# Dense part of an attention and mixture-of-experts layer: rows transposed one tile sooner, the output product in parts of three tiles and one, x transposed inside the value product

## The chip, the core and the metric

One Trainium2 chip, one core. The metric is device time in microseconds (us), the median of several executions; lower is better. TensorE (PE) multiplies, VectorE (DVE), ScalarE (ACT) and GpSimd (POOL) do the rest, the sync engine (SP) issues most DMAs. Matmuls write to PSUM, of which the kernel uses three pairs of banks in turn (`ring`) and one more pair (`scr`).

## The reference

4096 tokens (2 sequences of 2048) with 256 features go through a layer of two halves. All data are float32.

```python
x = x + attn(layernorm(x))     # qkv = rms(b) @ w_qkv.T; q, k, v; q = rms(q); k = rms(k); w = exp(k)
                               # y = sigmoid(q) * cumsum(w*v) / (cumsum(w) + 1e-6); u, g = split(y @ w_swiglu.T)
                               # attn = b + (u * silu(g)) @ w_out.T
x = x + ffn(layernorm(x))      # 16 experts, top 4 of a softmax router, hidden width 176; a shared expert of 704
                               # with a sigmoid gate; the weighted expert outputs are added to the shared one
```

## The kernel before

The work has a dense part (0 to some 740 us) and an expert part behind it. The dense part takes the tokens in 8 chunks of 512, four tiles of 128 rows each. Each float32 product is made of three matmuls of a rounded upper part and a lower part (`_hi`, `_lo`; `three()`), so every operand is split first: ScalarE or VectorE writes the upper part, VectorE or GpSimd the lower.

A software pipeline runs over the chunks in turns: `pre`, `first`, six turns `steady` in a hardware loop, `tail`, `last`. A turn works on three chunks at once: the shared expert and the router of the chunk before (`turn.shared`), the output half of attention of its own chunk (`turn.front`), and the projections of the next (`turn.next`). Each engine walks through its own program written out by hand, and the engines wait for each other on semaphores; a `Signal` counts the events of one semaphore in a fixed order. Nothing reorders instructions, so what stands ahead on an engine is done first.

What TensorE does in a steady turn, in `turn_` of the tensor block: transposes of the normalized rows `xn2` ("x"); the shared expert's up products `G5`, `G0` to `G4` and down products `D0`, `D1`; the first products of the front, `S0` to `S3` (12 matmuls of 512 columns each), with `counts()` of the router between; transposes of `bnorm` ("b"); the projections k and q from `feat_hi`, `feat_lo`; `S4` to `S7`; the column sums "stat"; the output products `W0` and `W1` for two tiles each (48 matmuls of 256 columns each); the value product v. Every one of these fills a bank pair, in the order of the list `FILLS`; `bank_pair()` waits until the fill three places ahead has been read.

VectorE: `split_lo(turn, "x")` at the turn's start writes the upper and lower part of x (four operations), attention and the shared products follow; `product()` multiplies each S or G by its gate; the router's steps run between the products (`ROUTING`: `route_rank`, `route_slots`, `route_odds` behind S0, S2 and S3), `route_shares` behind `split_lo(turn, "b")`. `result(w)` adds the output product to the residual and takes mean and variance, `rows_normed(w)` makes xn2 once GpSimd has raised the variance to the power -0.5. The cumulative sums of w (`scans`, four of them) have `rows_normed(0)` between their halves.

GpSimd makes the lower parts of the hidden tiles (`lower`), the powers, and issues the 16 indirect DMAs of a turn that scatter token rows into the experts' lists (`scatter`): 2 between the lower parts, 4 ahead of the first power, 3 ahead of the second, 7 behind.

The sync engine loads `xin` for the next chunk once the residual `res` has been made, stores `sum_a` and `sum_b`, and in the turn `first` copies the expert weights into rows (`weight_rows()`, seven DMAs from HBM to HBM).

Of the kernel before, what the change touches and what calls it, by code (L numbers as in the profile page):

```python
# [138 lines left out]
FRONT_A = 4  # L139
FILLS = ["x", *SHARED_UP, "D0", "D1", *FRONT_UP[:FRONT_A], "b", "k", "q", *FRONT_UP[FRONT_A:], "stat", "W0", "W1", "v"]  # L140
# [4 lines left out]
def build(nc, x, w1, w_up, w_down, out, xn2_rows, acc, ids, picked):  # L145
# [4 lines left out]
    with ctx:  # L150
# [120 lines left out]
        pair_full = Signal(sem("pair_full"), [*FRONT_UP, "W0", "W1"], ["x", *SHARED_UP, "D0", "D1"],  # L271
# [3 lines left out]
        pair_done = Signal(sem("pair_done"), [*FRONT_UP, "W0", "W1"], ["x", *SHARED_UP], ["b"],  # L275
                           order=[e for e in FILLS if e not in ("stat", "D0", "D1", "k", "q", "v")])
        norm1 = Signal(sem("norm1"), (), (), ["stats", "aggr", "ve", "u0", "u1", "ue", "scale", "b"])
        norm2 = Signal(sem("norm2"), [f"{e}{w}" for w in range(2) for e in ("stats", "aggr", "ve", "xn2_")])
# [6 lines left out]
        x_top = Signal(sem("x_top"), (), ["hi0", "lo0", "hi1"])  # L285
# [119 lines left out]
        def _(sp):  # L405
# [29 lines left out]
            def turn_(turn):  # L435
# [35 lines left out]
                if turn.kind == "first":  # L471
                    sp.dma_start(sum_a[TOKENS:TOKENS + P, :], padrow[:, 0:D]).then_inc(zero_out, 16)
                    weight_rows()
                    sp.dma_start(listed[E * SPAN:LISTED, :].rearrange("(e p) d -> p e d", p=P),
                                 padrow[:, :].unsqueeze(1).to_broadcast([P, E, XW])).then_inc(pad_out, 16)
# [30 lines left out]
        def _(pe):  # L506
# [30 lines left out]
            def down(turn, events, w0, hidden, late):  # L537
# [3 lines left out]
                for fs in (range(n - late), range(n - late, n)):  # L541
                    for event, first in events:
                        if fs[0] == 0:
                            pair[event] = bank_pair(turn, event)
                        for h, t in enumerate((first, first + 1)):
                            for i in fs:
                                f = int(hidden[i][1:])
                                if t == 0:

                                    pe.wait_ge(*hid_low.at(turn, hidden[i]))  # L550
                                mm = three(ring[:, pair[event], h, 0:D],
                                           (hid_hi[:, f, t * P:(t + 1) * P], hid_lo[:, f, t * P:(t + 1) * P]),
                                           (whi_c(w0 + f * D, D), wlo_c(w0 + f * D, D)), i == 0, i == n - 1)
# [3 lines left out]
            def turn_columns(turn, event, rows, ready):  # L557
                s = bank_pair(turn, event)
                for w in range(2):
                    pe.wait_ge(*ready[w])  # L560
                    for k in range(KD):
                        for t in range(2 * w, 2 * w + 2):
                            mm = pe.transpose(ring[:, s, k, t * P:(t + 1) * P], rows[:, t, k * P:(k + 1) * P], ident[:, :])
# [5 lines left out]
            def turn_(turn):  # L569
                def shared_up(*which):  # L570
                    for i in which:
                        f = int(SHARED_UP[i][1:])
                        proj(turn, SHARED_UP[i], (SG0 + SIP + f * P, SG0 + f * P), 2 * SIP, feat_hi, feat_lo)

                def shared_up_with_router():

                    f, s = ST - 1, bank_pair(turn, SHARED_UP[0])
                    for k in range(KD):
                        pe.wait_ge(*(pair_done.at(turn, "x") if k else x_top.at(turn, "lo0")))
                        for h, c in enumerate((SG0 + SIP + f * P, SG0 + f * P)):  # L580
                            mm = three(ring[:, s, h, :], (whi_c(c + k * 2 * SIP, P), wlo_c(c + k * 2 * SIP, P)),
                                       (feat_hi[:, k, :], feat_lo[:, k, :]), k == 0, k == KD - 1)
# [24 lines left out]
                if turn.shared:  # L607
                    turn_columns(turn, "x", xn2, [norm2.before(turn, f"xn2_{w}") for w in range(2)])
                if turn.shared:
# [16 lines left out]
                    down(turn, (("D0", 0), ("D1", 2)), SD0, SHARED_UP, late=2)  # L626
# [8 lines left out]
                if turn.next:  # L635

                    turn_columns(turn, "b", bnorm, [norm1.at(turn, "b")] * 2)
# [5 lines left out]
                if turn.front:  # L643
                    front_up(*range(FRONT_A, FT))
# [110 lines left out]
        def _(act):  # L755
# [41 lines left out]
            def turn_(turn):  # L797
# [77 lines left out]
                if turn.next:  # L875
                    turned(turn, "b")

# [24 lines left out]
                if turn.front:  # L902
                    hidden(turn, FRONT_UP[FRONT_A:], between, log_table)
# [72 lines left out]
        def _(dve):  # L976
# [12 lines left out]
            def split_lo(turn, event):  # L989
                if event == "x":  # L990

                    dve.wait_ge(*pair_full.at(turn, "x"))
                    for k in range(KD):
                        V.tensor_copy(feat_hi[:, k, :], ring[:, slot_of(turn, "x"), k, :]).then_inc(*x_top.did(turn, f"hi{k}"))
                        dve.wait_ge(*x_top.at(turn, f"hi{k}"))
                        V.tensor_tensor(feat_lo[:, k, :], ring[:, slot_of(turn, "x"), k, :], feat_hi[:, k, :].bitcast(F32),
# [207 lines left out]
            ROUTING = [(route_rank,), (), (route_slots,), (route_odds,)]  # L1204

            def turn_(turn):
# [10 lines left out]
                if turn.shared:  # L1217
                    split_lo(turn, "x")
# [29 lines left out]

                def result(w):

                    dve.wait_ge(*pair_full.at(turn, f"W{w}"))
                    V.tensor_tensor(x1[:, 2 * w:2 * w + 2, :], res[:, 2 * w:2 * w + 2, :],
                                    ring[:, slot_of(turn, f"W{w}"), :, 0:D], ALU.add).then_inc(*pair_done.did(turn, f"W{w}"))
                    dve.wait_ge(*pair_done.at(turn, f"W{w}"))
                    for t in range(2 * w, 2 * w + 2):
# [3 lines left out]
                    for t in range(2 * w, 2 * w + 2):  # L1259
# [3 lines left out]
                    V.tensor_scalar(sc2[:, 0, 2 * w:2 * w + 2], mv2[:, 2 * w:2 * w + 2, 1], LN_EPS, None, ALU.add  # L1263
                                    ).then_inc(*norm2.did(turn, f"ve{w}"))

                def rows_normed(w):
                    dve.wait_ge(*pows.at(turn, ("n2a", "n2b")[w]))
                    for t in range(2 * w, 2 * w + 2):
# [42 lines left out]
                if turn.front:  # L1311
                    for f in range(FRONT_A):
# [6 lines left out]
                        if turn.kind == "first" and f + 3 < len(PIECES):  # L1319
                            lower_weights([f + 3])  # L1320
# [7 lines left out]
                if turn.front and turn.shared:  # L1328
                    route_shares(turn)
                if turn.next:  # L1330
# [261 lines left out]
```

## Time and profile before

| | |
|---|---|
| time, median of 3 runs | 1122.97 us (1122.78 to 1123.37) |
| profiled execution, its own time | 1129.45 us |
| its span, first to last instruction | 1127.7 us |
| mean granted TensorE clock | 0.912 |
| TensorE busy | 912.7 us (81%) |
| VectorE busy | 712.8 us (63%) |
| GpSimd busy | 559.4 us (50%) |
| ScalarE busy | 511.9 us (45%) |

Busy times are sums over the whole span and say little about one stage. A row of the order of time gives start and duration in us, and in brackets how long the engine was idle before it and what released it. A granted clock of 1.00 is 2.4 GHz, 0.50 is 1.2 GHz, and a value between is a mean over both.

### The profile page before, as it was taken

What the parts mean: (1) busy time and instruction counts of PE and PEld (TensorE: products, weight loads), DVE (VectorE), ACT (ScalarE), POOL (GpSimd) and SP (SyncE); (2) the same over time, 40 slices, a digit from 0 to 9 for tenths busy, and PEclk for the clock granted to TensorE, in tenths of its full rate; (3) what the DMA queues carried; (4) which work ended last, traced back from release to release, by engine and by line L of the source; (5) the groups of instructions that cost most, each with busy time, mean ns of one, the idle gap of its engine ahead of it and who ended that gap; (6) DMA issues with size and microseconds to landing.
All of it is one profiled execution on the core that took longest, in us unless ns stands there. A gap on an engine that the chain in (4) does not pass through costs nothing.

```text
span 1127.7 us, 20769 instructions
## 1 busy us (share of the span) xinstructions
PE 912.7 (81%) x5376; PEld 812.0 (72%) x5377; DVE 712.8 (63%) x1802; ACT 511.9 (45%) x1087; POOL 559.4 (50%) x463
## 2 busy tenths in 40 slices
PE   3279948898898899889889897727999999999930
PEld 2168836786787787778778786516999989999930
DVE  4755734684783883783883863775776767767723
ACT  3545414444445345345345331544655556656520
POOL 2042212733733743643634637382776767777740
PEclk9689968998999999898999998867999999999975
DMA  6000950210210210210210204394877777777759
GB/s 246 19 1 14 315 170 1 103 37 5 97 37 10 92 37 16 87 37 16 87 37 21 82 19 174 136 334 104 131 133 128 130 129 125 133 125 130 120 126 363
DMA packets 78480, 115.78 MB, mean 103 GB/s; under 512 B 8784, under 2 KB 66256, under 8 KB 78064
## 3 DMA queue, kind: packets, MB, share of 16 engines
q1 hardware_dynamic: 50368, 73.28, 20.2%
q0 software_dynamic: 26928, 37.90, 18.9%
q10 hardware_dynamic: 1152, 4.19, 0.9%
q8 instruction: 17, 0.28, 0.1%
q14 instruction: 15, 0.12, 0.0%
HBM read 59.51 MB, written 65.27 MB: 111 GB/s over the span
## 4 chain that ended last, share of the span: by engine, by line
PE 33%; issue 32%; POOL 23%; DMA 6%; DVE 2%; ACT 2%; SPq 1%; POOLq 0%; DVEq 0%; ACTq 0%
PE ring L511 20%; POOL listed L1521 11%; POOL hid_lo L1463 10%; PE scr L511 5%; PE ring L671 2%; DMA part<-sum_b 2%; PE ring L688 1%; PE scr L703 1%; PE scr L704 1%; DMA sum_a<-ysb,put_now 1%; PE ring L689 1%; DMA listed<-xrow,slot_u 1%; POOL sc L1489 1%; SPq L500 1%; DMA wraw<-w 1%
## 5 line engine op out<-in xcount | busy, mean ns | idle before, releaser
L1463 POOL TENSOR_TENSOR hid_lo<-hid,hid_hi 128x512 fp32r<-128x512 f32 x112 | 151.3, 1351 | 280.5 <-ACT hid_hi L773 280.0
L511 PE MATMUL ring<-feat_hi,whi 128*128 128x512 f32 x288 | 130.2, 452 | 57.0 <-DVE feat_lo L1000 37.2
L1521 POOL DMA_INDIRECT listed<-xrow,slot_u x128 | 143.6, 1122 | 37.1 <-issue 36.8
L1533 POOL DMA_INDIRECT sum_a<-ysb,put_now x72 | 112.3, 1560 | 78.3 <-ACT ysb L941 49.1
L1047 DVE TENSOR_TENSOR hid<-gate,ring 128x512 f32<-128x512 f32 x112 | 76.0, 679 | 97.9 <-ACT gate L780 94.9
L780 ACT ACTIVATE gate<-ring 128x512 f32<-128x512 f32 x112 | 67.2, 600 | 144.8 <-PE ring L511 144.6
L511 PE MATMUL ring<-whi,hid_hi 128*128 128x256 f32 x448 | 126.9, 283 | 1.7 <-POOL hid_lo L1463 1.7
L511 PE MATMUL ring<-whi,hid_lo 128*128 128x256 f32 x448 | 126.7, 283 | 0.0
L511 PE MATMUL ring<-wlo,hid_hi 128*128 128x256 f32 x448 | 126.7, 283 | 0.0
L1533 POOL DMA_INDIRECT sum_b<-ysb,put_now x72 | 112.1, 1556 | 27.5 <-DMA sum_b<-ysb,put_now 16.0
L511 PE MATMUL ring<-feat_lo,whi 128*128 128x512 f32 x288 | 124.8, 433 | 0.0
L511 PE MATMUL ring<-feat_hi,wlo 128*128 128x512 f32 x288 | 124.0, 431 | 0.0
L511 PE MATMUL ring<-y_hi,whi 128*128 128x512 f32 x256 | 102.4, 400 | 19.1 <-issue 19.1
L511 PEld LDWEIGHTS ring<-feat_hi,whi 128*128 128x128 f32 x288 | 62.4, 217 | 75.4 <-DVE feat_lo L1000 36.3
L511 PE MATMUL ring<-ew_hi,xt_hi 128*128 x288 | 100.5, 349 | 8.5 <-issue 8.5
L511 PE MATMUL ring<-y_lo,whi 128*128 128x512 f32 x256 | 101.4, 396 | 0.0
L511 PE MATMUL ring<-y_hi,wlo 128*128 128x512 f32 x256 | 101.1, 395 | 0.0
L511 PE MATMUL ring<-ew_hi,xt_lo 128*128 x288 | 94.1, 327 | 0.0
L511 PE MATMUL ring<-ew_lo,xt_hi 128*128 x288 | 93.9, 326 | 0.0
L511 PEld LDWEIGHTS ring<-whi,hid_hi 128*128 128x128 f32 x448 | 85.9, 192 | 2.7 <-POOL hid_lo L1463 2.1
L773 ACT CAST hid_hi<-hid 128x512 fp32r<-128x512 f32 x112 | 68.6, 613 | 40.2 <-DVE hid L1047 40.2
L511 PEld LDWEIGHTS ring<-wlo,hid_hi 128*128 128x128 f32 x448 | 85.9, 192 | 0.7
(207 smaller groups left out, 2272.0 us busy)
## 6 DMA issues: line engine op xcount, KB each, us to landing
xg<-listed SPq DMA_DIRECT2D x144, 144.0 KB
eraw<-w_rows SPq DMA_DIRECT2D x16, 608.0 KB, 9.8
w_rows<-w_up SPq DMA_DIRECT2D x1, 5632.0 KB, 22.4
xin<-x SPq DMA_DIRECT2D x8, 512.0 KB, 3.5
sum_b<-x SPq DMA_DIRECT2D x8, 512.0 KB, 3.2
sum_a<-xn SPq DMA_DIRECT2D x8, 512.0 KB, 2.9
part<-sum_a SPq DMA_DIRECT2D x8, 512.0 KB, 12.6
part<-sum_b SPq DMA_DIRECT2D x8, 512.0 KB, 14.1
```

The lines of the kernel that those rows point to most:

```text
L500: sp.dma_start(part[:, n, i, :], s[0:TOKENS, :].rearrange("(p i n) d -> i p (n d)", p=P, i=JOIN)[i]).then_inc(part_in[i], 16)
L511: mm = pe.matmul(out, lhs[a], rhs[b], start=first and n == 0, stop=last and n == 2)
L671: mm = pe.transpose(ring[:, 0, b, k * P:(k + 1) * P], xg[:, at, k * P:(k + 1) * P], ident[:, :])
L688: pe.transpose(ring[:, 2, b, 0:P], eh[:, b, 0:P], ident[:, :])
L689: mm = pe.transpose(ring[0:TWICE, 2, b, P:2 * P], eh[:, b, P:P + TWICE], ident[:, :])
L703: pe.matmul(scr[:, b, 0:D], ht_hi[0:TWICE, b, P:2 * P], ew_hi[0:TWICE, to], start=False, stop=False)
L773: nc.scalar.copy(hid_hi[:, f, :], hid[:, every.index(event) % 2, :]).then_inc(*hid_top.did(turn, event))
L780: nc.scalar.activation(gate[:, i % 2, :], ring[:, slot_of(turn, event), 1, :], ACT.Silu).then_inc(*silu.did(turn, event))
L1047: V.tensor_tensor(hid[:, i % 2, :], gate[:, i % 2, :], ring[:, slot_of(turn, event), 0, :], ALU.mult).then_inc(*pair_done.did(turn, event))
L1463: G.tensor_tensor(hid_lo[:, f, :], hid[:, silu.events[turn.kind].index(event) % 2, :], hid_hi[:, f, :].bitcast(F32), ALU.subtract).then_in ...
L1521: G.indirect_dma_start(out=listed, out_offset=bass.IndirectOffsetOnAxis(ap=slot_u[:, i:i + 1], axis=0), in_=xrow[:, i % TT, :], in_offset= ...
L1533: G.indirect_dma_start(out=sums[j % SUMS], out_offset=bass.IndirectOffsetOnAxis(ap=put_now[:, at:at + 1], axis=0), in_=ysb[:, j, :], in_of ...
```

## The change

- `FRONT_A` becomes 3 and `FRONT_B` is 4: b is transposed behind S2, and S3 follows it, ahead of k and q. On VectorE the split of b comes behind S2's product and `route_slots`; `route_odds` and S3's product follow it.
- `PARTS` cuts the output product into `W0` of three tiles and `W1` of one. In `W0` the three tiles lie side by side over the two banks of the pair.
- The transposes of x move from the start of the next turn to the end of this one, between the two halves of v. Their parts go into `y_hi`, `y_lo` instead of `feat_hi`, `feat_lo`, as v still reads the latter; the shared products read `y_hi`, `y_lo`.
- On VectorE the four scans of w come ahead of `result(0)`, both results ahead of both `rows_normed`, and the split of x stands at the end of the turn.
- On GpSimd all seven scatters come ahead of both powers.
- In the turn `first`, three weight splits on VectorE (`lower_weights`) come later, and on the sync engine a padding store, `weight_rows()` and the lists' padding come right behind the load of `xin`.

```diff
-FRONT_A = 4
-FILLS = ["x", *SHARED_UP, "D0", "D1", *FRONT_UP[:FRONT_A], "b", "k", "q", *FRONT_UP[FRONT_A:], "stat", "W0", "W1", "v"]
+FRONT_A, FRONT_B = 3, 4
+FILLS = [*SHARED_UP, "D0", "D1", *FRONT_UP[:FRONT_A], "b", *FRONT_UP[FRONT_A:FRONT_B], "k", "q", *FRONT_UP[FRONT_B:],
+         "stat", "W0", "W1", "x", "v"]
+PARTS = [range(0, 3), range(3, TT)]
...
+                if turn.kind == "first":
+                    sp.dma_start(sum_a[TOKENS:TOKENS + P, :], padrow[:, 0:D]).then_inc(zero_out, 16)
+                    weight_rows()
+                    sp.dma_start(listed[E * SPAN:LISTED, :].rearrange("(e p) d -> p e d", p=P),
+                                 padrow[:, :].unsqueeze(1).to_broadcast([P, E, XW])).then_inc(pad_out, 16)
...
-                    down(turn, (("W0", 0),), WO0, FRONT_UP, late=1)
-                    down(turn, (("W1", 2),), WO0, FRONT_UP, late=1)
+                    for w, tiles in enumerate(PARTS):
+                        down(turn, ((f"W{w}", tiles),), WO0, FRONT_UP, late=1, apart_by=D)
+
+                def values(h, s):
+
+                    for k in range(KD):
+                        at = QKV0 + 2 * D + h * P + k * 3 * D
+                        mm = three(ring[:, s, h, :], (whi_c(at, P), wlo_c(at, P)), (feat_hi[:, k, :], feat_lo[:, k, :]),
+                                   k == 0, k == KD - 1)
+                    return mm
                 if turn.next:
-                    proj(turn, "v", (QKV0 + 2 * D, QKV0 + 2 * D + P), 3 * D, feat_hi, feat_lo)
+                    v_pair = bank_pair(turn, "v")
+                    values(0, v_pair)
+                if turn.front:
+                    turn_columns(turn, "x", xn2, [norm2.at(turn, f"xn2_{w}") for w in range(len(PARTS))])
+                if turn.next:
+                    values(1, v_pair).then_inc(*pair_full.did(turn, "v"))
...
-            ROUTING = [(route_rank,), (), (route_slots,), (route_odds,)]
+            ROUTING = [(route_rank,), (), (route_slots,)]
...
                 if turn.next:
                     split_lo(turn, "b")
                 if turn.front and turn.shared:
+                    route_odds(turn)
+                if turn.front:
+                    for f in range(FRONT_A, FRONT_B):
+                        product(turn, f"S{f}")
+                if turn.front and turn.shared:
                     route_shares(turn)
+                if turn.kind == "first":
+                    lower_weights([3])
...
-                        scatter(2, 6)
+                        scatter(2, 9)
```

VectorE in a steady turn, around the split of b (`feat_lo<-ring,feat_hi`): the rows from the last step of `route_slots` (`slot_u`) on. `hid<-gate,ring` is the product of S3, the `rt` rows are `route_odds`. First before, then the change.

```order
L1119 CAST slot_u<-slot_f 128x16
L1036 REGISTER_ALU
L1047 TENSOR_TENSOR hid<-gate,ring 128x512
L1123 REGISTER_ALU
L1124 SCALAR_TENSOR_TENSOR rt<-odds,rt 128x64
L1126 TENSOR_SCALAR rt<-odds 128x64
L1062 REGISTER_ALU
L1127 RECIPROCAL rt<-rt 128x64
L1062 REGISTER_ALU
L1128 TENSOR_TENSOR rt<-rt 128x64
L1062 REGISTER_ALU
L1000 TENSOR_TENSOR feat_lo<-ring,feat_hi 128x1024
```

```order
L1141 CAST slot_u<-slot_f 128x16
L1022 TENSOR_TENSOR feat_lo<-ring,feat_hi 128x1024
L1145 REGISTER_ALU
L1146 SCALAR_TENSOR_TENSOR rt<-odds,rt 128x64
L1148 TENSOR_SCALAR rt<-odds 128x64
L1084 REGISTER_ALU
L1149 RECIPROCAL rt<-rt 128x64
L1084 REGISTER_ALU
L1150 TENSOR_TENSOR rt<-rt 128x64
L1084 REGISTER_ALU
L1058 REGISTER_ALU
L1069 TENSOR_TENSOR hid<-gate,ring 128x512
```

The split has moved ahead of `route_odds` and of the product of S3.

VectorE at the end of a steady turn, from the scaling of q on (`qsb<-qsb,bnorm`). `wsum` rows are scans, `x`, `st`, `mv` and `sc` rows are `result`, `xn` rows `rows_normed`. First before, with the rows of the second `result` left out, then the change, to the first row of the split of x.

```order
L1341 TENSOR_TENSOR qsb<-qsb,bnorm 128x1024
...
L1252 TENSOR_TENSOR x<-res,ring 128x512
L1256 BN_STATS st<-x 128x6 x2
...
L1263 TENSOR_SCALAR sc<-mv 128x2
...
L1233 SCALAR_TENSOR_TENSOR wsum<-ones_row,wend,ksb 128x256 x2
L1267 REGISTER_ALU
L1269 TENSOR_SCALAR xn<-x,mv,sc 128x256 x2
L1233 SCALAR_TENSOR_TENSOR wsum<-ones_row,wend,ksb 128x256 x2
```

```order
L1373 TENSOR_TENSOR qsb<-qsb,bnorm 128x1024
...
L1253 SCALAR_TENSOR_TENSOR wsum<-ones_row,wend,ksb 128x256 x4
...
L1276 TENSOR_TENSOR x<-res,ring 128x768
L1281 BN_STATS st<-x 128x6 x3
...
L1276 TENSOR_TENSOR x<-res,ring 128x256
...
L1288 TENSOR_SCALAR sc<-mv 128x1
...
L1294 TENSOR_SCALAR xn<-x,mv,sc 128x256 x3
...
L1294 TENSOR_SCALAR xn<-x,mv,sc 128x256
L1014 REGISTER_ALU
L1016 CAST y_hi<-ring 128x512
```

All four scans stand ahead of the first `result` now, and no xn row stands between them.

The sync engine's DMAs from the first turn's load of `xin` to that of the first steady turn. First before, then the change.

```order
L440 DMA xin<-x 128x4x256
L469 DMA sum_b<-x 128x4x256
L472 DMA sum_a<-padrow 128x256
L426 DMA w_rows<-w_up 2048x704
L427 DMA w_rows<-w_down 16x88x256
...
L474 DMA listed<-padrow 128x16x288
...
L440 DMA xin<-x 128x4x256
```

```order
L442 DMA xin<-x 128x4x256
L446 DMA sum_a<-padrow 128x256
L428 DMA w_rows<-w_up 2048x704
L429 DMA w_rows<-w_down 16x88x256
...
L448 DMA listed<-padrow 128x16x288
L477 DMA sum_b<-x 128x4x256
...
L442 DMA xin<-x 128x4x256
```

The store of `sum_b`, which waits for the end of the turn, now stands behind the copies instead of ahead of them.

## Rows read from the trace of the kernel before

**Rows 1.** Waits of TensorE, 0 to 740 us: total, times, longest.

```profile
PE ring L511 <- DVE feat_lo L1000: 37.2, 8, 7.1
...
PE ring L563 <- DVE xn L1269: 18.9, 8, 3.4
PE scr L592 <- DVE selb L1087: 16.0, 2, 15.5
...
PE ring L511 <- DVE hid L1047: 7.5, 2, 5.7
```

**Rows 2.** TensorE in order of time, second steady turn: start, duration.

```profile
243.65 0.40 PE L511 MATMUL ring<-y_hi,whi 128*128 128x512 f32 x1
...
260.47 0.79 PE L511 MATMUL ring<-feat_hi,whi 128*128 128x512 f32 x1 [4.61 <-DVE feat_lo L1000]
...
279.80 0.28 PE L511 MATMUL ring<-whi,hid_hi 128*128 128x256 f32 x1
...
294.05 0.60 PE L563 MATMUL ring<-ident,xn 128*128 128x128 f32 x4
...
299.06 0.80 PE L511 MATMUL ring<-feat_hi,whi 128*128 128x512 f32 x1 [1.51 <-DVE feat_lo L996]
```

**Rows 3.** Busy time by stretch; the number after POOL's is the granted clock.

```profile
77.10:83.10 6.00, 5.96 (x20) 4.79 (x21) 0.35 (x1) 1.41 (x2) 0.00 (x0) 0.73 0.00 0
...
591.90:597.90 6.00, 6.00 (x19) 4.75 (x20) 0.99 (x5) 1.41 (x2) 0.00 (x0) 0.72 0.00 0
...
299.10:305.10 6.00, 6.00 (x20) 4.86 (x21) 3.65 (x5) 1.18 (x2) 4.50 (x5) 0.74 0.29 103
...
712.40:715.40 3.00, 3.00 (x12) 2.17 (x12) 2.84 (x8) 2.93 (x5) 1.30 (x1) 1.00 0.00 0
```

**Rows 4.** TensorE in order of time: first matmul of `W0`, two turns.

```profile
96.02 0.28 PE L511 MATMUL ring<-whi,hid_hi 128*128 128x256 f32 x1
...
197.14 0.28 PE L511 MATMUL ring<-whi,hid_hi 128*128 128x256 f32 x1
```

**Rows 5.** Sync engine's DMA issues in order of time.

```profile
44.15 0.38 SPq L440 DMA_DIRECT2D xin<-x  x1
...
111.72 0.97 SPq L426 DMA_DIRECT2D w_rows<-w_up  x1
...
143.34 6.44 SPq L440 DMA_DIRECT2D xin<-x  x1
```

**Rows 6.** VectorE in order of time, first steady turn.

```profile
157.20 1.41 DVE L1008 BATCH_NORM_STATS2 st<-xin 128x6 f32<-128x256 f32 x4 [17.93 <-DMA xin<-x]
```

**Rows 7.** VectorE in order of time, around the split of b.

```profile
253.87 1.20 DVE L1112 TENSOR_TENSOR rt<-rt,nth 128x256 f32<-128x256 f32 x1
...
256.11 0.17 DVE L1119 CAST slot_u<-slot_f 128x16 uint32<-128x16 f32 x1
...
259.11 1.23 DVE L1000 TENSOR_TENSOR feat_lo<-ring,feat_hi 128x1024 fp32r<-128x1024 f32 x1
```

**Rows 8.** VectorE in order of time, end of the second steady turn.

```profile
286.49 1.22 DVE L1341 TENSOR_TENSOR qsb<-qsb,bnorm 128x1024 f32<-128x1024 f32 x1
...
291.62 1.39 DVE L1233 TENSOR_TENSOR_SCAN wsum<-ones_row,wend,ksb 128x256 f32<-128x256 f32 x2
...
293.15 0.69 DVE L1252 TENSOR_TENSOR x<-res,ring 128x512 f32<-128x512 f32 x1
...
296.02 0.82 DVE L1269 TENSOR_SCALAR xn<-x,mv,sc 128x256 f32<-128x256 f32 x2 [0.84 <-POOL sc L1489]
```

**Rows 9.** ScalarE in order of time, first turn.

```profile
68.40 1.50 ACT L760 CAST whi<-wraw 128x1536 fp32r<-128x1536 f32 x1
```

**Rows 10.** TensorE in order of time, k of the first turn.

```profile
77.14 0.79 PE L511 MATMUL ring<-feat_hi,whi 128*128 128x512 f32 x1 [7.12 <-DVE feat_lo L1000]
```

**Rows 11.** GpSimd in order of time, scatters.

```profile
284.21 0.99 POOL L1521 DMA_INDIRECT listed<-xrow,slot_u  x1 [0.16 <-issue]
```

**Rows 12.** Costliest groups of the page: busy us, mean ns, idle before.

```profile
L1521 POOL DMA_INDIRECT listed<-xrow,slot_u x128 | 143.6, 1122 | 37.1 <-issue 36.8
```

More of the change, by code:

```diff
@@ L535, in proj, with down @@
                 mm.then_inc(*pair_full.did(turn, event))
-            def down(turn, events, w0, hidden, late):
+            def down(turn, events, w0, hidden, late, apart_by):
                 n, pair = len(hidden), {}
                 for fs in (range(n - late), range(n - late, n)):
-                    for event, first in events:
+                    for event, tiles in events:
                         if fs[0] == 0:
                             pair[event] = bank_pair(turn, event)
-                        for h, t in enumerate((first, first + 1)):
+                        for t in tiles:
+                            h, at = divmod((t - tiles[0]) * apart_by, CHUNK)
                             for i in fs:
@@ L625, in turn_ @@
                         shared_up(5)
-                    down(turn, (("D0", 0), ("D1", 2)), SD0, SHARED_UP, late=2)
+                    down(turn, (("D0", range(0, 2)), ("D1", range(2, TT))), SD0, SHARED_UP, late=2, apart_by=CHUNK)
                 if turn.front:
@@ L643, in turn_ @@
                 if turn.front:
[L644 removed]
+                    front_up(*range(FRONT_B, FT))
                 if turn.next:
@@ L876, in turn_ @@
                     turned(turn, "b")
+                if turn.front:
+                    hidden(turn, FRONT_UP[FRONT_A:FRONT_B], between)
+                if turn.next:
                     def take(part, to):
@@ L902, in turn_ @@
                 if turn.front:
-                    hidden(turn, FRONT_UP[FRONT_A:], between, log_table)
+                    hidden(turn, FRONT_UP[FRONT_B:], between, log_table)
                 else:
@@ L1335, in turn_ @@
                 if turn.front:
-                    for f in range(FRONT_A, FT):
+                    for f in range(FRONT_B, FT):
                         product(turn, f"S{f}")
+                        if turn.kind == "first" and f < FRONT_B + 2:
+                            lower_weights([f])
                 if turn.next:
@@ L1342, in turn_ @@
                                         ALU.mult).then_inc(*mid.did(turn, part + "r"))
+                if turn.next:
+                    if turn.front:
+                        dve.wait_ge(*mid.at(turn, "kvend"))
+                    dve.wait_ge(*rms_done.at(turn, "w"))
+                    scans(wsum, ksb, wend, "wsum", lambda: None)
                 if turn.front:
@@ L1347, in turn_ @@
                     dve.wait_ge(*res_done.at(turn, "res"))
-                    result(0)
-                if turn.next:
-                    if turn.front:
-                        dve.wait_ge(*mid.at(turn, "kvend"))
-                    dve.wait_ge(*rms_done.at(turn, "w"))
-                def early_rows():
-                    if turn.front:
-                        if turn.kind != "first":
-                            dve.wait_ge(acc_out, (turn.t + 1) * 16 if turn.kind == "steady" else (CHUNKS - 1) * 16)
-                            dve.wait_ge(*pair_full.at(turn, "x"))
-                        rows_normed(0)
-                if turn.next:
-                    scans(wsum, ksb, wend, "wsum", early_rows)
-                else:
-                    early_rows()
-                if turn.front:
-                    result(1)
-                    rows_normed(1)
+                    for w in range(len(PARTS)):
+                        result(w)
+                    if turn.kind != "first":
+                        dve.wait_ge(acc_out, (turn.t + 1) * 16 if turn.kind == "steady" else (CHUNKS - 1) * 16)
+                        dve.wait_ge(*pair_full.before(turn, "x"))
+                    for w in range(len(PARTS)):
+                        rows_normed(w)
+                    split_lo(turn, "x")
             steps(dve, turn_)
```

63 lines of the change are left out of this document (29 added, 34 removed).

## Prediction

> **What bounds the kernel now.** I read the waits of TensorE first. Over the dense part (0 to 740 us) the engine stops for few things [rows 1]: the low half of the normalized rows b (`feat_lo`, 37.2 us in 8 stops), the normalized rows xn for the next tile product (18.9 us in 8), and once, for 15.5 us, the routing mask `selb`. Then its order of time for one steady turn [rows 2]: the turn's `S0` starts at 243.65, the projection k at 260.47 after a 4.61 us stop, the output product `W0` at 279.80; the transposes of x start at 294.05, and the first shared product at 299.06, after stops of some 2.3 us for xn (18.9 over 8 [rows 1]) and 1.51 us for `feat_lo`. Outside these stops TensorE runs without a gap, so what is saved on it in a turn is saved on the whole dense part. A stop costs twice: the granted clock falls to half, the lower of its two levels, and stays there for a few us after the restart. Six us after the k restart have a mean clock of 0.73 in the first of seven turns and 0.72 in the last, 0.66 over the seven, so 6 x 0.34 = 2.0 us of work are lost; after the x stops it is 0.74, or 1.56 us [rows 3].
>
> The turns are of very unequal length. From `W0` to `W0` the first steady turn takes 197.14 - 96.02 = 101.12 us [rows 4], the next 279.80 - 197.14 = 82.66. The difference, 18.46, is the `selb` stop and the slow clock behind it. Its cause is on the DMA queue [rows 5]: the sync engine is busy from 111.72 with copying expert weights (`w_rows`), reaches the load of `xin` at 143.34 only, and VectorE, ready at 157.20 - 17.93 = 139.27, gets its tile at 157.20 [rows 6].
>
> **The change part by part.** *Expert copies earlier.* The diff also moves `weight_rows()` and two padding stores, from behind the first turn's `sum_b` store to right behind its load of `xin` at 44.15 [rows 5]. The sync queue's 31.6 us of issue (111.72 to 143.34) would run from 44.5 to some 76, and the transfers, 45.5 us by the time `xin` took to get through, to about 90. The `sum_b` store that now stands behind them went out just ahead of 111.72, so it loses nothing. The next `xin` load then meets a free queue, VectorE does not stop, and the first steady turn costs what the second does: **18.4 us** off. If the tile still came late, 0.
>
> *b one tile sooner, steady turns.* Before, TensorE does S0 to S3, transposes b, and waits. Now it transposes b after S2, and S3 lies over the split of b. The split on VectorE still stands behind S2's product and `route_slots`, which ends at 256.28 [rows 7]; what falls out from ahead of it is S3's product and `route_odds` (256.32 to 259.11). So the split runs 256.3 to 257.5 instead of 259.11 to 260.34, and k starts at 257.65 instead of 260.47: 2.8 us. TensorE's own work ends at 255.86 (260.47 - 4.61) as before, so a stop of 1.8 us remains in place of 4.61. Does the clock fall in it? In the last turn TensorE stops once for 7.5 - 5.7 = 1.8 us [rows 1], and the 3 us behind that run at clock 1.00 [rows 3]. Hence I give the 2.0 us back as well: 4.8 us a turn, **29.0** in six steady turns; if it falls, 17.0. The product of S3 now waits behind the split and `route_odds`, some 3.4 us later than it did; its bank is needed only by S4, 5.5 us after k starts, and its hidden tile by W. `route_shares` and the sums of squares stay ahead of need.
>
> `route_slots` holds one 256-column operation that takes 1.20 us beside GpSimd's `hid_lo` [rows 7], against 0.41 a tile for the 256-column xn rows (0.82 for two) [rows 8]. The Trainium skill (SBUF — State Buffer, section Who interferes with whom) says that VectorE operations with two SBUF inputs, or in a two-port mode, and GpSimd instructions reading SBUF exclude one another for a whole instruction. By it the 1.20 stays, as the `hid_lo` of S1 is where it was; and the new order sets GpSimd's second power right beside the three xn rows, where one must wait for the other: that would be 0.7 us a turn, 4.9 in all, off the x part below, and 1069. In this trace the two xn rows take 0.82 with GpSimd at work beside them, so I put no such delay into the sum.
>
> *b in the first turn.* Three weight splits (`wlo`) leave the products S0 to S2 and come after b. ScalarE is then the last: its third weight cast, 68.40 for 1.50 us [rows 9], then the hidden tile of S2 and the top half of b, some 0.6 and 1.0, then the split 1.23: k at 72.9 instead of 77.14 [rows 10], 4.2 us, and 6 x 0.27 = 1.6 of clock: **5.8**; without the clock 4.2. The splits sit between S4 and S6 now; the last must be done by `W0`, which leaves about 1 us.
>
> *The end of the turn.* Times from the start of `W0`; 96 matmuls of W and 12 of v fill 14.25 us [rows 2], 0.12 and 0.23 each. New order on VectorE: scale q (ends 287.71, so 7.9), four scans of 0.7 (two take 1.39 [rows 8]) and a copy: 10.9. Then `result` of three tiles: for two it takes from 293.15 to where VectorE waits for the power, 296.02 - 0.84 = 295.18: 2.03; by the parts that grow I estimate 2.75 for three and 1.35 for one: 13.65 and 15.0. GpSimd now issues seven scatters before the first power instead of four: the first starts at 284.21, 4.4 [rows 11], and one costs (143.6 + 37.1) / 128 = 1.41 [rows 12], so 14.3; the two powers (about 0.85 each, the gap 295.18 to 296.02) end at 15.2 and 16.0. The xn rows of three tiles end at 16.4, of the last at 16.8, the transposes at 17.2. TensorE: W ends at 11.5; v's first half needs `W0`'s bank, freed by the add at 11.9, so it runs to 13.4; then a pause until 16.4 and the transposes. The second half of v (1.4) covers nearly all of the split (1.5): the first shared product can start at 18.7, instead of 19.26. Two shared tiles (24 matmuls) later it was 19.26 + 5.5 + 1.56 = 26.3. Now, if the clock falls in the pause (some 3.8 us between products): 17.2 + 1.4 + 5.5 + 1.6 = 25.7, a gain of 0.6. If not: 18.7 + 5.5 = 24.2, 2.1. The pause is nearer to the old one (from 294.05 to 299.06 with no products, 5.0) than to 1.8, so mostly the former: 0.8 a turn over seven turns, **5.6**. Should scatters or powers take 1 us more, it is nothing. VectorE's attention chain starts where it did: the split ends at 20.2 now, 20.5 before. In the tail turn the scatters, not TensorE, set when the last turn goes on; I count 0.
>
> Sum: 18.4 + 29.0 + 5.8 + 5.6 = 58.8. The profiled execution took 1129.45 (span 1127.7), 0.6% over the median of 1122.97; its own time would be 1070.7, and a median 1122.97 - 58.8 = **1064**.
>
> **Rivals.** (a) The clock falls in the 1.8 us stop too, since the transposes of b lie close ahead: 7 x 2.0 lost, 1078. For it: each longer stop has that result; against it the row at 1.00. (b) The end of the turn gives nothing or costs 0.8, by the powers' place behind three more scatters, by the second power and the xn rows holding each other up (0.85 us in each of seven turns), or by v waiting for its bank: 1070 to 1075. For it: three more things stand ahead of xn than before; against it: each has a price in a row, and they are in the chain above. (c) The tile of the first steady turn stays late for another reason: 1082. Against it: only one such stop in the trace. (d) The clock holds in the pause inside v: 7 x 1.3 more, 1055. (e) Slower than before: the 45 us of expert copies, now in flight beside the first turn, hold up that turn's own `xin`, which before had the queue to itself. Landing at 90, behind them, it moves b (transposed at about 67) by some 30 us, and the sum is still 28 faster; it decides only if the copies hold the queue until about 120, 76 us instead of 45. `xin` is issued ahead of them, which speaks against it. (f) The compiler's order leaves the split behind `route_odds`: the order above shows it ahead.
>
> **How the numbers follow.** My forecast (1056 to 1072) has 0.64; (a) 0.10, (b) beyond that range 0.08, (c) 0.05, (d) 0.10, (e) 0.02, no effect 0.01. The range 1052 to 1080 takes in (a), (b) and (d) with some room and leaves out (c), (e) and two of them together. A change under 0.2% (2.2 us) is about what a measurement of this kernel cannot tell from none: faster 0.97, same 0.01, slower 0.02.
>
> **What would show it.** Right: no `selb` stop near 163 and `W0` to `W0` of the first steady turn like the others, near 77; a stop of 1.8 us before k at clock 1.00; a stop inside v of about 3 us, and the `feat_lo` stop for the shared product gone. Wrong: a low clock behind k (a), a longer pause inside v with the powers late on GpSimd (b), a DMA wait on VectorE in the first or second turn (c, e).

## The result, and the profile after

The changed kernel takes 1077.18 us (median of 4, 1074.70 to 1078.61) against 1123.17 for the kernel before on the same chip: ratio 0.958, 95% interval 0.955 to 0.961, 46.0 us faster; 58.8 were forecast. The profiled execution of the changed kernel took 1074.70 us (span 1072.9).

The waits of TensorE over the dense part, in the columns of [rows 1]:

```profile
PE ring L568 <- DVE xn L1294: 21.2, 8, 3.8
PE ring L514 <- DVE feat_lo L1022: 20.9, 8, 2.7
...
PE ring L514 <- DVE y_lo L1018: 1.6, 1, 1.6
...
PE scr L597 <- DVE selb L1109: 0.5, 1, 0.5
```

The 15.5 us stop for `selb` is gone. The stops ahead of k fell from 37.2 us to 20.9, none over 2.7. The stop for the low half of x at the head of a turn is left only once, in the last turn. TensorE in order of time gives the places, with `W0` of the first two turns first [rows 4], then the second steady turn [rows 2]:

```profile
91.31 0.28 PE L514 MATMUL ring<-whi,hid_hi 128*128 128x256 f32 x1
...
170.34 0.28 PE L514 MATMUL ring<-whi,hid_hi 128*128 128x256 f32 x1
...
214.89 0.40 PE L514 MATMUL ring<-y_hi,whi 128*128 128x512 f32 x1
...
229.76 0.72 PE L514 MATMUL ring<-feat_hi,whi 128*128 128x512 f32 x1 [2.63 <-DVE feat_lo L1022]
...
248.72 0.28 PE L514 MATMUL ring<-whi,hid_hi 128*128 128x256 f32 x1
...
264.76 1.09 PE L568 MATMUL ring<-ident,xn 128*128 128x128 f32 x8 [2.46 <-DVE xn L1294]
...
267.36 0.50 PE L514 MATMUL ring<-y_hi,whi 128*128 128x512 f32 x1
```

From `W0` to `W0` it is 79.03 us and then 78.38, instead of 101.12 and 82.66. k starts 14.87 us behind `S0`, not 16.82; forecast was 14.0, with a stop of 1.80 and not 2.63. The granted clock is the number after GpSimd's in the next view, the six microseconds behind the restart of k and behind the transposes of x in that turn [rows 3]:

```profile
229.76:235.76 6.00, 6.00 (x19) 4.81 (x20) 2.65 (x11) 1.98 (x3) 1.31 (x1) 0.72 0.00 0
...
265.61:271.61 6.00, 5.87 (x27) 4.51 (x26) 4.94 (x6) 2.16 (x3) 4.78 (x5) 1.00 0.30 107
```

So in this turn the clock fell where the forecast had it hold, and held where the forecast mostly had it fall. VectorE and, below it, GpSimd around the split of b [rows 7], and VectorE at the end of the turn [rows 8]:

```profile
225.11 1.20 DVE L1134 TENSOR_TENSOR rt<-rt,nth 128x256 f32<-128x256 f32 x1
226.34 1.40 DVE L1136 TENSOR_TENSOR rt<-rt 128x256 f32<-128x256 f32 x1
...
228.41 1.22 DVE L1022 TENSOR_TENSOR feat_lo<-ring,feat_hi 128x1024 fp32r<-128x1024 f32 x1
...
256.63 2.68 DVE L1253 TENSOR_TENSOR_SCAN wsum<-ones_row,wend,ksb 128x256 f32<-128x256 f32 x4
...
259.63 0.95 DVE L1276 TENSOR_TENSOR x<-res,ring 128x768 f32<-128x768 f32 x1
...
263.65 1.38 DVE L1294 TENSOR_SCALAR xn<-x,mv,sc 128x256 f32<-128x256 f32 x4
```

```profile
224.72 2.75 POOL L1489 TENSOR_TENSOR hid_lo<-hid,hid_hi 128x512 fp32r<-128x512 f32 x2 [1.67 <-ACT hid_hi L792]
...
262.67 1.75 POOL L1516 TENSOR_TENSOR sc<-sc,power 128x3 f32<-128x3 f32 x2
```

The second of the two wide routing operations, L1136, takes 1.40 us; before the change it is L1114 and takes 0.42 us in each steady turn, between GpSimd's lower halves of S1 and S2:

```profile
253.48 1.31 POOL L1463 TENSOR_TENSOR hid_lo<-hid,hid_hi 128x512 fp32r<-128x512 f32 x1 [1.65 <-ACT hid_hi L773]
255.10 0.42 DVE L1114 TENSOR_TENSOR rt<-rt 128x256 f32<-128x256 f32 x1
256.20 1.27 POOL L1463 TENSOR_TENSOR hid_lo<-hid,hid_hi 128x512 fp32r<-128x512 f32 x1 [1.41 <-ACT hid_hi L773]
```

Now the two lower halves run back to back, 224.72 to 227.47, across both operations. On ScalarE the upper half of S2 comes right behind its product (224.89), where before it stood behind the gate of S3 (255.02) and came at 255.51. The row [rows 7] of the first operation showed what GpSimd's half beside it costs, and the prediction left the second at its old time.

On the sync queue the expert copies begin at 45.15, and the next load of x goes out at 127.16 instead of 143.34 [rows 5]:

```profile
44.18 0.38 SPq L442 DMA_DIRECT2D xin<-x  x1
...
45.15 0.64 SPq L428 DMA_DIRECT2D w_rows<-w_up  x1
...
127.16 0.40 SPq L442 DMA_DIRECT2D xin<-x  x1
```

### The profile page after: what moved, and what is told of

Read it like the earlier page. It is cut to its first block, busy times and chain, and to the rows that moved or that the text cites. A ratio compares the mean times of both kernels' runs of the same rounds, so it can differ in the third digit from the quotient of the medians.

```text
span 1072.9 us, 20764 instructions
## 1 busy us (share of the span) xinstructions
PE 899.7 (84%) x5376; PEld 801.0 (75%) x5377; DVE 711.2 (66%) x1802; ACT 512.6 (48%) x1087; POOL 554.6 (52%) x463
## 4 chain that ended last, share of the span: by engine, by line
PE 65%; DVE 10%; issue 9%; DMA 6%; POOL 4%; ACT 4%; SPq 1%; DVEq 0%; POOLq 0%; ACTq 0%
PE ring L514 50%; PE scr L514 5%; POOL listed L1545 3%; PE ring L690 3%; DMA part<-sum_b 2%; PE ring L707 2%; PE scr L722 1%; PE scr L723 1%; DVE wsum L1253 1%; DMA sum_a<-ysb,put_now 1%; PE ring L708 1%; PE ring L568 1%; POOL hid_lo L1489 1%; DMA listed<-xrow,slot_u 1%; ACT hid_hi L792 1%
## 5 line engine op out<-in xcount | busy, mean ns | idle before, releaser
L514 PE MATMUL ring<-y_hi,whi 128*128 128x512 f32 x448 | 179.8, 401 | 26.8 <-issue 19.5
L514 PE MATMUL ring<-y_lo,whi 128*128 128x512 f32 x448 | 176.7, 394 | 0.0
L514 PE MATMUL ring<-y_hi,wlo 128*128 128x512 f32 x448 | 176.3, 394 | 0.0
L1545 POOL DMA_INDIRECT listed<-xrow,slot_u x128 | 139.1, 1087 | 37.7 <-issue 37.2
L514 PEld LDWEIGHTS ring<-y_hi,whi 128*128 128x128 f32 x448 | 85.6, 191 | 47.5 <-issue 22.1
L514 PEld LDWEIGHTS ring<-y_hi,wlo 128*128 128x128 f32 x448 | 85.2, 190 | 18.4
L514 PEld LDWEIGHTS ring<-y_lo,whi 128*128 128x128 f32 x448 | 85.4, 191 | 16.5
L976 ACT ACTIVATE eg<-ring 128x176 f32<-128x176 f32 x144 | 45.9, 319 | 87.6 <-PE ring L514 87.6
## 6 DMA issues: line engine op xcount, KB each, us to landing
part<-sum_b SPq DMA_DIRECT2D x8, 512.0 KB, 13.7
```

The costliest lines, as they stand in the source:

```text
L514: mm = pe.matmul(out, lhs[a], rhs[b], start=first and n == 0, stop=last and n == 2)
L976: nc.scalar.activation(eg[:, b, :], ring[:, 1, b, 0:EI], ACT.Silu).then_inc(silu_done[j], 1)
L1545: G.indirect_dma_start(out=listed, out_offset=bass.IndirectOffsetOnAxis(ap=slot_u[:, i:i + 1], axis=0), in_=xrow[:, i % TT, :], in_offset= ...
```

## Experiments

Three theories had to be told apart for the 12.8 us that are missing. T1: the copies are worth less than 18.4. T2: b is worth less, by a longer stop and the fallen clock (rival a). T3: the end of the turn is worth less (rival b). The first three kernels take the change apart, the others test the stop and the clock by themselves. Each was timed in 4 executions beside 7 of the kernel before on the same chip (4 for the changed kernel); the two repeats are one execution each. The clock columns are read from one profiled execution of each kernel. They count, over seven turns, the six-microsecond stretches with a mean granted clock under 0.95, and give the work lost in them, the sum of 6 x (1 - clock). The eighth stretch behind x, in the `tail` turn, is slow in every kernel (0.50 to 0.74) and is left out.

| kernel | us (range) | before, us | ratio, 95% | clock behind k: turns, us lost | behind x |
|---|---|---|---|---|---|
| before | 1123.17 (1122.78 to 1127.27) | | | 7, 14.2 | 7, 12.4 |
| copies only | 1111.22 (1109.50 to 1112.11) | 1123.81 | 0.9876 (0.9852 to 0.9900) | 7, 13.4 | 7, 14.0 |
| copies and b | 1081.57 (1076.98 to 1083.67) | 1123.81 | 0.9603 (0.9570 to 0.9636) | 0, 0 | 7, 12.2 |
| copies and x | 1103.57 (1101.45 to 1105.56) | 1123.81 | 0.9812 (0.9785 to 0.9839) | 7, 16.7 | 7, 5.8 |
| all: the changed kernel | 1077.18 (1074.70 to 1078.61) | 1123.17 | 0.9580 (0.9550 to 0.9611) | 7, 11.6 | 3, 2.2 |
| filler ahead of k | 1068.55 (1067.10 to 1069.87) | 1123.81 | 0.9505 (0.9483 to 0.9527) | 0, 0 | 4, 6.0 |
| split first | 1055.69 (1054.57 to 1056.56) | 1125.09 | 0.9383 (0.9358 to 0.9408) | 0, 0 | 3, 2.0 |
| no stop | 1054.76 (1053.88 to 1057.09) | 1125.09 | 0.9378 (0.9351 to 0.9405) | 0, 0 | 7, 8.3 |
| no stop, filler in the pause | 1047.13 (1046.31 to 1048.25) | 1125.54 | 0.9312 (0.9292 to 0.9332) | 0, 0 | 0, 0 |
| x sooner | 1060.59 (1060.05 to 1061.49) | 1125.54 | 0.9431 (0.9412 to 0.9451) | 1, 1.7 | 0, 0 |
| no stop and x sooner | 1040.92 (1039.94 to 1042.57) | 1125.09 | 0.9248 (0.9224 to 0.9271) | 0, 0 | 0, 0 |

### The copies alone

The kernel before with the five lines of the sync engine moved:

```
+                if turn.kind == "first":
+                    sp.dma_start(sum_a[TOKENS:TOKENS + P, :], ...
+                    weight_rows()
...
                 def store_acc():
```

> The kernel before with the expert copies moved behind the first turn's load of x on SyncE's queue, nothing else. The prediction's term: the first steady turn is late by 18.4 us only because its x is late, so 18.4 us less than before, about 1105 us, and W0 to W0 from the first to the second turn near 82.7 us, as in the turns behind it. Rival c (the tile is late for another reason): within 3 us of before. Rival e (the copies now hold up a load of x that sets the end): slower than before by up to 10 us. The trace of the changed kernel (79.03 us there against 101.12) speaks for the first.

It is 12.6 us faster by the medians (13.9 by the ratio, 11.2 to 16.6), not 18.4. In its profile `W0` starts at

```profile
95.48 0.28 PE L512 MATMUL ring<-whi,hid_hi 128*128 128x256 f32 x1
...
179.70 0.28 PE L512 MATMUL ring<-whi,hid_hi 128*128 128x256 f32 x1
```

84.22 us apart, and 82.37 to the next: the long turn is gone. Rivals c and e fall with that. The 1.9 us that are left are about what that turn loses more by its clock, 0.50 behind x and 0.57 behind k against 0.72 and 0.72 in the next, or 2.2 us. Against the first profile of before (span 1127.7) its span of 1110.0 is 17.7 shorter, so the stretch was read rightly, yet the medians differ by 12.6. Hence the second profile of before:

> The kernel before, unchanged, profiled a second time. Moving the expert copies alone took 17.7 us off the profiled span and 12.6 us off the median, and the first profiled execution of before lies 6.5 us over its median. If its wait for x in the first steady turn differs from one execution to the next, this execution is nearer 1123 us and that wait is some 6 us shorter than 15.5 us on TensorE (17.93 on VectorE), the other turns the same. If a profile as such lengthens the wait: about 1129 us and 15.5 us again. If the excess lay elsewhere: about 1123 us with the same 15.5 us.

It took 1125.90 us. The same stop on TensorE, and the same wait on VectorE, in that execution:

```profile
160.12 0.25 PE L592 MATMUL scr<-selb,earlier 128*128 128x80 bf16 x1 [11.51 <-DVE selb L1087]
```

```profile
154.10 1.41 DVE L1008 BATCH_NORM_STATS2 st<-xin 128x6 f32<-128x256 f32 x4 [13.97 <-DMA xin<-x]
```

11.51 us against 15.49, 13.97 against 17.93 [rows 6]; the span is 3.6 us shorter. From `W0` to `W0` this first steady turn takes 97.93 us and the next 82.30:

```profile
95.42 0.28 PE L511 MATMUL ring<-whi,hid_hi 128*128 128x256 f32 x1
...
193.35 0.28 PE L511 MATMUL ring<-whi,hid_hi 128*128 128x256 f32 x1
```

So the turn is 15.6 us longer than the next here, and 18.5 in the first profile. The wait for x behind the copies differs from one execution to the next, and the first profile had caught a long one. T1 holds: 97.93 less the 84.22 that the turn takes with the copies moved is 13.7, within the measured interval; the 18.4 came from a single reading of a wait that varies, and took the turn to become quite as short as the next.

### b alone, and the end of the turn alone

Both contain the moved copies. The one has the order of the tiles and of VectorE's routing from the diff, and keeps x and the parts of W as before; the other sets

```
-FRONT_A, FRONT_B = 3, 4
+FRONT_A, FRONT_B = 4, 4
```

and puts `route_odds` and the weight splits back to where they were.

> The changed kernel without its edits at the end of a turn: expert copies moved, b transposed one tile sooner, while x is transposed at the head of the next turn and W0 and W1 are two tiles each, as before. The prediction's terms: 18.4 + 29.0 + 5.8 = 53.2 us less than before, 1070 us. The reading of the changed kernel's trace: TensorE's stop ahead of k shrinks from 4.61 us to 2.63 and not to 1.8, and the granted clock falls behind it all the same, so b gives about 2.0 us in each of 6 turns and 4.8 in the first: 18.4 + 16.8 = 35 us less, 1088 us.

> The changed kernel with b transposed behind four tiles again: expert copies moved, W0 and W1 of three tiles and one, x transposed between the halves of v. The prediction's terms: 18.4 + 5.6 = 24 us less than before, 1099 us. Its rival d (the clock holds in the pause inside v): about 33 us less, 1090 us. The reading of the changed kernel's trace (2.06 us less from W0 to the logits in each of 7 turns, and some 3 us in the last turn): 36 us less, 1087 us. The stop ahead of k should be 4.6 us again.

b adds 29.65 us to the copies, far more than the 16.8 that I read from the changed kernel's trace, and less than the 34.8 forecast. The stops ahead of k sum to 20.9 us, as in the changed kernel, against 37.4 with the copies alone: 16.5 us, where the forecast's stops come to 21.0. And the clock holds behind each of the seven in the table, stops of 2.57 to 2.65 us. The two stretches of the second steady turn, k above and x below:

```profile
231.02:237.02 6.00, 6.00 (x26) 4.99 (x27) 3.06 (x11) 2.78 (x4) 1.32 (x1) 1.00 0.00 0
...
267.65:273.65 6.00, 6.00 (x20) 4.89 (x21) 3.73 (x5) 1.18 (x2) 4.54 (x5) 0.75 0.29 105
```

13.4 us of clock came back, the forecast's 13.6. So of T2 only the longer stop is a loss: 0.8 us in six turns. The end of the turn, alone, adds 7.65 us to the copies, and 4.4 on top of b; the forecast was 5.6. The 7.65 is clear of noise. The 4.4 is not, as the times with b alone spread over 6.7 us and overlap with those of the changed kernel, so whether the end of the turn is worth 1.2 us less (T3) stays open. My expectation of 36 us from the changed kernel's trace missed too, to the other side (20.2 measured): I had read that trace as if the place where the clock falls belonged to an edit. With b alone the clock falls behind x in all seven turns, with both edits behind k instead, and the lost work is 12.2 and 13.8 us in all. The second profile of the changed kernel was to show whether that is a matter of chance:

> The changed kernel, unchanged, profiled a second time. In its first profile the granted clock falls behind the 2.63 us stop ahead of k in 7 of 7 turns and hardly in the pause inside v; in the kernel without the edits at the end of a turn it is the other way about, 0 of 7 behind a 2.61 us stop ahead of k. If which stop the clock falls in hangs on the order of the work, the same 7 of 7 are to be seen again. If it differs from one execution to the next, some turns now fall inside v, with about the same time. About 1077 us either way.

It took 1073.88 us. Six of seven turns fall behind k (10.0 us lost), two behind x (1.4): nearly the same, but the first turn's k now runs at 1.00, and one of the two falls behind x is in another turn than before. So where the clock falls goes mostly with the kernel, and in single turns with the execution. The Trainium skill (TensorE: Matmul & The Clock Gate, section What's actually happening) says that the chip judges the engine's activity on a schedule that does not start over with a kernel, so that the same kernel loses different amounts from run to run; these two profiles agree, with 13.8 us lost in one and 11.4 in the other.

### Is the stop what the clock falls for?

Ten matmuls whose product nobody reads stand in the stop ahead of k:

```
+                    if turn.front:
+                        for n in range(10):
+                            pe.matmul(scr[:, 0, :], whi_c(QKV0, P), y_hi[:, 0, :], start=True, stop=True)
                     pe.wait_ge(*pair_done.at(turn, "b"))
```

> The changed kernel with ten matmuls added on TensorE between the tile S3 and the wait ahead of k, in the seven turns that have that stop; their product is read by nobody. At 0.235 us each they fill 2.35 of the 2.63 us stop. If the idle stop is what the granted clock falls for, the slow 3.0 to 3.5 us behind each restart go, which is worth half of them: about 1.6 us in 7 turns, 11 us less than the changed kernel, 1066 us. If the clock falls for another reason (the transposes of b, or the kind of work behind the stop): no less than the changed kernel, 1077 us. If the added work delays k: up to 3 us more.

8.6 us less than the changed kernel, of 11 expected. Behind k, the second row, the clock is 1.00 in seven of seven turns, but behind x it now falls in four, as in the first row and not in the third:

```profile
184.26:190.26 6.00, 6.00 (x22) 4.78 (x21) 4.99 (x6) 1.02 (x1) 4.78 (x5) 0.72 0.30 108
...
227.77:233.77 6.00, 6.00 (x26) 4.98 (x27) 3.05 (x10) 2.77 (x4) 1.32 (x1) 1.00 0.00 0
...
262.04:268.04 6.00, 5.88 (x28) 4.52 (x27) 4.94 (x6) 2.16 (x3) 4.78 (x5) 1.00 0.30 108
```

11.6 us come back at k and 3.8 are lost at x. In this kernel the idle stop is what the clock falls for behind k, not the transposes of b, which are all there. The stop is not enough by itself, as with b alone the clock held behind the same stop.

### The stop itself

```
-            ROUTING = [(route_rank,), (), (route_slots,)]
+            ROUTING = [(route_rank,), (), ()]
...
                 if turn.front and turn.shared:
+                    route_slots(turn)
                     route_odds(turn)
```

> The changed kernel with the split of b on VectorE ahead of the four operations that fill the slots, instead of behind them. If the stop ahead of k is 2.63 us and not 1.8 because of those four operations (two of them 1.20 and 1.40 us beside GpSimd's work), the split starts when the upper half is there (226.42 in the turn of 229.76) and k restarts 2.0 us sooner, with a stop of about 0.6: 7 x 2.0 = 14 us less than the changed kernel, 1063 us, and 11 us more, 1052 us, if the clock then falls at neither stop of a turn. If it falls in one stop of each turn whichever is left: 1063 us, with the slow stretch inside v. Rival (another wait then holds k, as the upper half on ScalarE): within 3 us of 1077 us.

21.5 us less than the changed kernel, against its own before 23.4: nearly the larger figure. VectorE in the second steady turn, and k on TensorE:

```profile
221.49 1.23 DVE L1022 TENSOR_TENSOR feat_lo<-ring,feat_hi 128x1024 fp32r<-128x1024 f32 x1 [1.60 <-ACT feat_hi L811]
...
222.97 0.42 DVE L1134 TENSOR_TENSOR rt<-rt,nth 128x256 f32<-128x256 f32 x1
223.42 0.43 DVE L1136 TENSOR_TENSOR rt<-rt 128x256 f32<-128x256 f32 x1
```

```profile
222.85 0.49 PE L514 MATMUL ring<-feat_hi,whi 128*128 128x512 f32 x1 [0.67 <-DVE feat_lo L1022]
```

The split waits for its upper half only, the stop is 0.67 us (in the six steady turns; the first turn has none of this routing and keeps its 2.60), and both wide operations take 0.42 where GpSimd has no lower half beside them. The Trainium skill (SBUF — State Buffer, section Who interferes with whom) lets a VectorE operation with two SBUF inputs and a GpSimd instruction that reads SBUF run only one after the other; the rows agree (1.40 against 0.43). The prediction had looked for this rule's price in the xn rows, where it did not come: the four rows take 1.38 us, less than twice the 0.82 of two before [rows 8].

The remaining 0.67 goes with a change on ScalarE, the upper half of b ahead of that of S2:

```
-                    hidden(turn, FRONT_UP[:FRONT_A], between)
-                if turn.next:
+                    hidden(turn, FRONT_UP[:FRONT_A], between, (lambda: turned(turn, "b")) if turn.next else None)
+                elif turn.next:
                     turned(turn, "b")
```

> As the kernel with the split ahead of the slots, and on ScalarE the upper half of b ahead of the upper half of the tile S2. The upper half can then start at 224.6 and the split end at 226.9, ahead of the end of S3 at 227.1: no stop ahead of k, 7 x 2.63 = 18 us less than the changed kernel, 1059 us; 11 us more, 1048 us, if the clock falls nowhere in a turn. Rival (the lower half of S2, now 1 us later on GpSimd, holds up something else): between 1063 and 1077 us.

TensorE runs into k without a stop in the steady turns, which is 4.6 us less idle, and yet the time is 0.9 us shorter only, which the ranges cannot tell from none. The gain went to the clock: behind x it now falls in all seven turns, 8.3 us lost where the kernel with the short stop lost 2.0, as in

```profile
257.41:263.41 6.00, 6.00 (x24) 4.93 (x23) 4.94 (x6) 1.66 (x3) 4.78 (x5) 0.83 0.27 98
```

### The pause inside v

Eight matmuls, unread as well, between v's first half and the transposes of x:

```
                     values(0, v_pair)
+                    if turn.front:
+                        for n in range(8):
+                            pe.matmul(scr[:, 0, :], whi_c(QKV0, P), feat_hi[:, 0, :], start=True, stop=True)
```

> The kernel without the stop ahead of k (1054.8 us), with eight matmuls added on TensorE in the pause inside v, between its first half and the transposes of x; their product is read by nobody. They fill 1.88 of the 2.46 us. In that kernel the clock falls in this pause in 7 of 7 turns, for 1.8 to 3.1 us. If the idle pause is what it falls for: 0.9 to 1.5 us less in 7 turns, about 8 us, 1047 us. If the added matmuls make no difference to the clock: 1055 us; if they delay the transposes, up to 3 us more.

7.6 us less, as expected: 8.3 us of lost clock are 0. And the pause made shorter instead, in the changed kernel: two of the four scans go behind the split of x, and two scatters behind the powers.

```
-                    scans(wsum, ksb, wend, "wsum", lambda: None)
+                    scan(wsum, ksb, wend, 0)
...
                     split_lo(turn, "x")
+                if turn.next:
+                    scanned(scan(wsum, ksb, wend, 1), wsum, wend, "wsum")
...
-                        scatter(2, 9)
+                        scatter(2, 7)
...
-                        scatter(9, TT * TOPK)
+                        scatter(7, TT * TOPK)
```

> The changed kernel with the two scans of wsum behind the split of x and two scatters behind the powers, and the stop ahead of k left as it is, 2.63 us. The pause inside v goes from 2.46 us to 1.27 and the shared expert starts 1.3 to 1.5 us sooner in 7 turns: 10 us less than the changed kernel, 1067 us, if the clock falls ahead of k in each turn as it does in the changed kernel. If the clock falls only where the turn also has the longer pause: 11 us more, 1056 us. Rival (the scans hold up the next turn's attention): within 3 us of 1077 us.

16.6 us less, between the two figures (19.0 against its own before). The pause is 1.27 us in each steady turn, which is 8.3 us over seven; the stop ahead of k is still 2.58 to 2.63, but the clock falls behind it in one turn of seven. So a 2.6 us stop alone mostly leaves the clock up, and the same stop beside a second one of 2.46 us lost it in seven and six turns of seven in the two profiles of the changed kernel. That is no rule by length either: the kernel without a stop ahead of k falls in the same 2.46 us pause in seven of seven. What decides between them stays open.

Last, no stop ahead of k and x sooner together:

> As the kernel without the stop, and at the end of a turn two of the four scans of wsum on VectorE go behind the split of x, and two scatters on GpSimd from ahead of the powers to behind them. The first addition to the residual starts 1.7 us sooner, so the pause inside v goes from 2.46 us to about 1.0 and the shared expert starts some 1.4 us sooner in 7 turns: 10 us less than the kernel without the stop. If the clock fell in one stop of a turn there, it has no stop over 1.1 us left to fall in: 8 to 11 us more. From 1059 us that makes 1049 or 1040 us; from 1048 us, 1038. Rival (the scans now hold up the next turn's attention, or GpSimd the powers): no less than the kernel without the stop.

1040.92 us, the fastest: 84.2 us under before, 36.3 under the changed kernel. TensorE's wait for xn in the second steady turn is

```profile
249.63 1.09 PE L568 MATMUL ring<-ident,xn 128*128 128x128 f32 x8 [1.27 <-DVE xn L1301]
```

and no restart in the seven turns falls under 1.00.

## Why the prediction came out as it did

The time lies in the range (1052 to 1080), 13 us over the forecast and outside the narrower one (1056 to 1072). The two large terms, the copies and b, were sized too large, and the clock fell in other places than the sum had it. That the time still came inside the range is in part luck, as the two misses on the clock nearly cancel.

- **Expert copies, 18.4.** The mechanism is shown: moved alone, they make the first steady turn 84.22 us long, near the 82.37 of the next. The size is 12.6. The term that failed is the price of the wait, taken from one execution (6.5 us over the median) and then subtracted from the median. The prediction had both numbers, 1070.7 and 1064, and took the lower.
- **b, steady and first turn, 34.8.** 29.65 measured. The step that failed is "the split runs 256.3 to 257.5": the changed order brings GpSimd's lower half of S2 beside the second wide operation of `route_slots`, which takes 1.40 us instead of 0.42, and the stop is 2.6 us and not 1.80. The split moved ahead of `route_slots` shows that this block held it up; that GpSimd's work is why the operation is longer rests on the rows, 1.40 beside it and 0.42 without. In the first turn k came at 72.34 (73.50 in the second profile), forecast 72.9.
- **The clock in the stop ahead of k** holds, as forecast, with b alone (0 of 7 turns), though behind a stop of 2.6 us, longer than the 1.8 us one of which the prediction had a row. In the changed kernel it falls in 7 of 7, which is rival (a), at a cost of 11.6 us. There the step "Hence I give the 2.0 us back as well" failed; why the clock falls in the one kernel and not in the other is open.
- **The end of the turn, 5.6.** 4.4 on top of b, not clear of noise, and 7.65 without it, which is, so rival (b) falls. The chain was sized well: counted from `W0`, the xn rows end at 16.3 (forecast 16.8), the transposes at 17.1 (17.2), the first shared product starts at 18.6 (18.7). The step that failed is "so mostly the former": the clock held in the pause in four turns of seven and fell briefly in three, which is rival (d). (a) and (d) came together and nearly cancel, 11.6 us lost at k against 10.0 less lost at x than with b alone, so that neither shows in the time.
- **Sum.** 12.6 + 29.65 + 4.4 = 46.65, measured 46.0. The missing 12.8 us are 5.8 of the copies, 5.2 of b, 1.2 of x, and 0.6 between two series of measurements. The parts are differences along one row of kernels, so they add up whatever each is worth, and those next to b alone are uncertain by some us.

## What to carry to other kernels

A stall that ends with a transfer is worth what it is worth in the median execution: read it in two profiles before it becomes the largest term. An operation that an edit moves is to be priced beside its new neighbours on the other engines, not at its old duration; the place of one block of routing operations on VectorE was worth 21 us here. And where an engine's clock falls after stops, count the stops of a whole turn together: removing one may only move the slow stretch into the next. Here the counted turns lost nothing only where both stops of a steady turn were short or filled.

## What was not expected of the hardware

- Ten unread matmuls in a stop of 2.63 us made the kernel 8.6 us faster, eight in a pause of 2.46 us another one 7.6 us.
- Stops of nearly the same length on TensorE, 2.57 to 2.66 us, ahead of the same work were followed by a clock of 1.00 in all seven turns of one kernel and of 0.72 to 0.74 in all seven of another.
- The wait for one 512 KB load of x behind the expert copies was 17.93 us in one execution and 13.97 in another, and the kernel that has it ran from 1122.08 to 1129.45 us. That this wait makes all of the spread is not shown.
